# Expert tiles of two widths over one weight ring, with an fp32 down product for the narrow ones

### What does this kernel compute?

```python
def _L0_ffn_ref(x, router_w, router_b, gate_up_proj, gate_up_proj_bias, down_proj, down_proj_bias):
    logits = x @ router_w + router_b                    # x: 1250 x 512, 8 experts
    top_w, sel = jax.lax.top_k(logits, 2)
    top_w = jax.nn.softmax(top_w, axis=-1)
    ...
    def body(acc, params):                              # for each expert
        Wgu, bgu, Wd, bd, w_e = params                  # Wgu 512 x 2048, Wd 1024 x 512, fp32
        gate, up = jnp.split(x @ Wgu + bgu, 2, axis=-1)
        act = (up + 1.0) * gate * _sigmoid(1.702 * gate)
        return (acc + (act @ Wd + bd) * w_e[:, None], None)
x = x + gnn(layernorm(x)); x = x + ffn(layernorm(x))
```

### Which lines change?

Slots now count in units of 128: 27 units, cut into ten wide tiles (256 slots) and seven narrow ones (128 slots), still 17 tiles in all. Tiles 1, 3, 6, 8, 11, 13 and 16 are narrow. The routing arithmetic on VectorE gets longer, since it splits each expert's slots into wide and narrow tiles. Each tile still loads all twelve chunks of its expert. The ring has fourteen chunks and lies over memory that `x_in` and `xT` also use, so no weights are loaded before the routing is done. A gate/up chunk is now one transfer with runs of 1 KB, where it was two with runs of 512 bytes. Narrow tiles keep their activations in fp32 and multiply them with the raw fp32 down chunks, which are not converted. The gate/up banks are four, not three.

```diff
-SLOTS = 256
-SLOT_GROUPS = SLOTS // P
-MOE_TILES = (TOP_K * NODES - TOP_K) // SLOTS + EXPERTS
+UNITS = (TOP_K * NODES - TOP_K) // P + EXPERTS
+NARROW = EXPERTS - 1
+WIDE = (UNITS - NARROW) // 2
+MOE_TILES = WIDE + NARROW
+SLOTS = UNITS * P
+NARROW_AT = [(n + 1) * MOE_TILES // NARROW - 1 for n in range(NARROW)]
+WIDTH = [1 if k in NARROW_AT else 2 for k in range(MOE_TILES)]
...
-    RING = 6
-    AHEAD = 2
+    RING = 14
+    AHEAD = {2: 2, 1: 3}
+    SPLIT_IN = {2: {3: 0, 4: 1, 5: 2, 6: 3, 7: 4}, 1: {2: 0, 3: 1, 4: 2, 5: 3, 6: 4, 7: 5}}
...
-        pair_bank, turn_bank, down_bank, route_bank = bank[0:3], bank[3:5], bank[5:7], bank[7]
+        pair_bank, turn_bank, down_bank, route_bank = bank[0:3] + bank[7:8], bank[3:5], bank[5:7], bank[7]
...
+        x_in = ring_room[:, 8 * CHUNK:8 * CHUNK + TILES * D].rearrange("p (t d) -> p t d", t=TILES)
+        xT = ring_room[:].bitcast(F16)[:, 0:2 * KT * PAD].rearrange("p (a k n) -> p a k n", a=2, k=KT)
...
         def _(sp):      # load_weights: one chunk at a time, in order
...
-                    if c >= RING:
-                        sp.wait_ge(S["w_ready"], c - RING + 1)
+                    if i == DOWN and k >= 2:
+                        store_rows(k - 2)
+                    if c >= RING:
+                        j, n = divmod(c - RING, CHUNKS_OF)
+                        if WIDTH[j] == 1 and n >= I_T:
+                            sp.wait_ge(S["down_mm"], GROUPS_TO[j + 1])
+                        else:
+                            sp.wait_ge(S["w_ready"], converted(j, n) + 1)
...
-            load_weights(0, 0, 0, I_T)
-            sp.wait_ge(S["scattered"], 16 * 2 * TILES)
-            load_rows(0, 0)
-            load_weights(0, 0, I_T, CHUNKS_OF)
-            for k in range(1, MOE_TILES):
-                if k == 1:
-                    sp.wait_ge(S["tiles_known"], 1)
+            sp.wait_ge(S["tiles_known"], 1)
+            for k in range(MOE_TILES):
...
+                if k:
+                    load_rows(k, e)
+                load_weights(k, e)
+                if k == 0:
+                    sp.wait_ge(S["scattered"], 16 * 2 * TILES)
+                    load_rows(k, e)
...
         def _(pool):
-            pool.wait_ge(S["stored"], 16 * SLOT_GROUPS * (MOE_TILES - 1))
+            pool.wait_ge(S["w_ready"], converted(MOE_TILES - 1, I_T))
+            pool.wait_ge(S["stored"], 16 * GROUPS_TO[MOE_TILES - 1])
...
         def _(dve):
+            def rest_of(k):
+                for n in range(len(SPLIT_IN[WIDTH[k - 1]]) if k else I_T, CHUNKS_OF if WIDTH[k] == 2 else I_T):
+                    weights_lo(k, n)
...
             def gate(m):
...
+                out = gated[:, m % 2, 0:n] if WIDTH[k] == 2 else act_whole[:, k % 2, i, :]
+                dve.scalar_tensor_tensor(out, b[:, n:2 * n], cols[:, k % 2, 2, I_T + i:I_T + i + 1],
+                                         gated[:, m % 2, 0:n], ALU.add, ALU.mult).then_inc(S["act_ready"], 1)
             def act_rest(m):
+                if WIDTH[k] == 1:
+                    return
...
             for m in range(STEPS):      # ScalarE has the same order, with weights_hi and sigmoid
                 k, i = divmod(m, I_T)
                 gate(m)
-                tile, n = divmod(m - AHEAD, I_T)
-                if m >= AHEAD and n < DOWN:
-                    weights_lo(tile, I_T + n)
-                elif m >= AHEAD and tile + 1 < MOE_TILES:
-                    weights_lo(tile + 1, n - DOWN)
+                split = SPLIT_IN[WIDTH[k]] if k + 1 < MOE_TILES else {}
+                burst = i == AHEAD[WIDTH[k]] - 1
+                if burst and WIDTH[k] == 1:
+                    rest_of(k)
+                if i in split and i < I_T - 1:
+                    weights_lo(k + 1, split[i])
                 act_rest(m)
+                if burst and WIDTH[k] == 2:
+                    rest_of(k)
...
-                if i == AHEAD - 1 and k:
-                    for n in range(DOWN, I_T):
-                        weights_lo(k, n)
+                if i in split and i == I_T - 1:
+                    weights_lo(k + 1, split[i])
...
         def _(pe):
             def down(k):
+                if WIDTH[k] == 1:
+                    pe.wait_ge(S["act_ready"], (k + 1) * I_T)
+                    for i in range(I_T):
+                        c = k * CHUNKS_OF + I_T + i // 2
+                        if i % 2 == 0:
+                            pe.wait_ge(raw_in[c % RING], 16 * (c // RING + 1))
+                        ins = pe.matmul(down_bank[0][:], act_whole[:, k % 2, i, :],
+                                        raw[:, c % RING, i % 2 * D:(i % 2 + 1) * D], start=i == 0, stop=i == I_T - 1)
+                    ins.then_inc(S["down_mm"], 1)
+                    return
...
-                pe.wait_ge(S["w_ready"], k * CHUNKS_OF + i + 1)
-                if m >= 3:
-                    pe.wait_ge(S["act_ready"], m - 2)
+                pe.wait_ge(S["w_ready"], converted(k, i // 2 * 2 + 1) + 1)
+                if m >= 4:
+                    pe.wait_ge(S["act_ready"], m - 3)
+                wide = WIDTH[k] * P
                 for u in range(2):
-                    ins = split_matmuls(pe, pair_bank[m % 3][:, u * SLOTS:(u + 1) * SLOTS],
+                    ins = split_matmuls(pe, pair_bank[m % 4][:, u * wide:(u + 1) * wide],
...
-                if i == AHEAD - 1 and k:
+                if i == AHEAD[WIDTH[k]] - 1 and k:
                     down(k - 1)
```

More of the change, by code:

```diff
@@ L77 @@
 assert GROUP < FIELD and ECOLS % SORT_BLK == 0 and DST_HALF * 2 == NODES
-SLOTS = 256
-SLOT_GROUPS = SLOTS // P
-MOE_TILES = (TOP_K * NODES - TOP_K) // SLOTS + EXPERTS
-FAR = 16384.0
+UNITS = (TOP_K * NODES - TOP_K) // P + EXPERTS
+NARROW = EXPERTS - 1
+WIDE = (UNITS - NARROW) // 2
+assert 2 * WIDE + NARROW == UNITS
+MOE_TILES = WIDE + NARROW
+SLOTS = UNITS * P
+NARROW_AT = [(n + 1) * MOE_TILES // NARROW - 1 for n in range(NARROW)]
+WIDTH = [1 if k in NARROW_AT else 2 for k in range(MOE_TILES)]
+NUMBER = [NARROW_AT.index(k) if k in NARROW_AT else k - sum(n < k for n in NARROW_AT) for k in range(MOE_TILES)]
+FIRST_SLOT = [(2 * WIDE + NUMBER[k]) * P if WIDTH[k] == 1 else 2 * NUMBER[k] * P for k in range(MOE_TILES)]
+GROUPS_TO = [sum(WIDTH[:k]) for k in range(MOE_TILES + 1)]
+assert FIRST_SLOT[-1] == SLOTS - P
+FAR = 16384.0
+I_T = FF // P
+DOWN = I_T // 2
+CHUNKS_OF = I_T + DOWN
+NARROW_TO = [sum(w == 1 for w in WIDTH[:k]) for k in range(MOE_TILES + 1)]
+ZERO_W = 2 * D
 NROWS = 96
@@ L203, in prepare @@
         gu_rows = sb("gu_rows", [P, P])
[L204 removed]
+        zero_rows = sb("zero_rows", [P, ZERO_W])
         counts = log_count[:]
@@ L293, in _ @@
             flat_counts = counts.rearrange("p t n -> p (t n)")
-            for c in range(0, TILES * NODES, SLOT_GROUPS * D):
-                cn = min(SLOT_GROUPS * D, TILES * NODES - c)
+            for c in range(0, TILES * NODES, ZERO_W):
+                cn = min(ZERO_W, TILES * NODES - c)
                 sp.dma_start(flat_counts[:, c:c + cn], zero_rows[:, 0:cn]).then_inc(counts_zeroed, 16)
@@ L301, in _ @@
                              ).then_inc(counts_zeroed, 16)
[L302 to L305, removed]
+            for u in range(0, UNITS, 2):
+                n = min(2, UNITS - u)
+                sp.dma_start(rows_in[u * P:(u + n) * P, :].rearrange("(p j) d -> p (j d)", p=P),
+                             zero_rows[:, 0:n * D]).then_inc(cols_out, 16)
+            sp.wait_ge(rstd_ready, 1)
             cols = gu_cols[:].rearrange("p s (e i) -> p s e i", e=EXPERTS)
@@ L1430, in experts @@
         weightT = sb("weightT", [EXPERTS, PAD])
-        greater = sb("greater", [P, TILES, EXPERTS, EXPERTS])
-        equal = sb("equal", [P, TILES, EXPERTS, EXPERTS])
+        n_pairs = TILES * EXPERTS * EXPERTS
+        greater, equal = (rows[:].rearrange("p b j d -> p (b j d)")[:, a * n_pairs:(a + 1) * n_pairs]
+                          .rearrange("p (t a b) -> p t a b", t=TILES, a=EXPERTS) for a in range(2))
         before = sb("before", [P, EXPERTS, EXPERTS])
@@ L1444, in experts @@
         padded = sb("padded", [P, EXPERTS], I32)
[L1445 to L1448, removed]
+        whole_units = sb("whole_units", [P, 2, EXPERTS], I32)
+        units = sb("units", [P, EXPERTS])
+        parts_of = sb("parts_of", [P, 2, EXPERTS])
+        caps = sb("caps", [P, 2])
+        over = sb("over", [P, 2])
+        moved = sb("moved", [P, 2, EXPERTS])
+        tiles_of = sb("tiles_of", [P, 2, EXPERTS])
+        tiles_before = sb("tiles_before", [P, 2, EXPERTS, EXPERTS])
+        base = sb("base", [P, 2, EXPERTS])
+        stop_tile = sb("stop_tile", [P, 2, EXPERTS])
+        wide_slots = sb("wide_slots", [P, EXPERTS])
+        offset = sb("offset", [P, 2, EXPERTS])
+        step = sb("step", [P, EXPERTS])
+        beyond = sb("beyond", [P, TILES, EXPERTS])
         slot = sb("slot", [P, TILES, EXPERTS])
@@ L1460, in experts, with converted, wide_steps @@
         first_rows, second_rows = x_in, y
```

(159 more changed lines are left out.)

163 lines of the change are left out of this document (82 added, 81 removed).

### Where does the old version spend its time?

How to read it: one execution, slowest core, us unless ns; L and a number is a source line. 1 busy time by engine, 2 the same in 40 slices (tenths; PEclk the granted TensorE clock), 3 DMA queues, 4 the chain that set the end, 5 groups by cost and what they waited for, 6 DMA issues and landing times. The chain is left out here.

```text
span 2519.1 us, 52519 instructions
## 1 busy us (share of the span) xinstructions
PE 2215.0 (88%) x19967; PEld 1538.7 (61%) x19967; DVE 1792.9 (71%) x3720; ACT 1295.7 (51%) x1873; POOL 842.4 (33%) x495
## 2 busy tenths in 40 slices
PE   5667399999989999989999989999936999999995
PEld 2222167776467776467776457776423777777773
DVE  9999865557855557855557865557874777887774
ACT  7541466663256663256664256664212666666662
POOL 1010164444564445564445554445313000000003
PEclk9878599999999999999999999999955999999997
DMA  8100100001010001010001000001035777777775
GB/s 291 47 11 1 34 14 13 12 10 35 20 29 10 3 21 34 14 34 3 10 22 34 13 23 13 12 21 35 1 92 174 228 227 224 226 223 226 226 231 166
DMA packets 225801, 193.22 MB, mean 77 GB/s; under 512 B 16348, under 2 KB 180758, under 8 KB 225620
## 3 DMA queue, kind: packets, MB, share of 16 engines
q1 hardware_dynamic: 222420, 180.53, 23.3%
q0 software_dynamic: 3200, 10.24, 1.3%
HBM read 156.01 MB, written 25.70 MB: 72 GB/s over the span
## 5 line engine op out<-in xcount | busy, mean ns | idle before, releaser
L842 POOL TENSOR_TENSOR gnn_work<-gnn_work 128x1250 f16<-128x1250 f32 x160 | 409.5, 2569 | 469.6 <-ACT gnn_work L1149 469.6
L100 PE MATMUL moe_bank<-moe_rowsT,moe_w_gu 128*128 128x256 f16 x3264 | 366.8, 274 | 4.5 <-issue 3.1
L977 DVE CUSTOM_DVE_ANT_0 gnn_work<-gnn_psum,log_count 128x1250 f32<-128x1250 f32 x160 | 233.6, 1460 | 180.5 <-PE gnn_psum L100 171.7
L100 PEld LDWEIGHTS moe_bank<-moe_rowsT,moe_w_gu 128*128 128x128 f16 x3264 | 318.5, 98 | 51.0 <-issue 7.2
L100 PE MATMUL gnn_psum<-gnn_qk 128*128 128x512 f16 (+1 forms) x1440 | 280.1, 340 | 20.2 <-DVE gnn_best L977 16.1
L1141 ACT ACTIVATE gnn_work<-gnn_work,gnn_shift 128x1250 f32<-128x1250 f32 x160 | 213.4, 1334 | 160.0 <-DVE gnn_shift L980 160.0
L100 PE MATMUL gnn_psum<-gnn_v,gnn_pT 128*128 128x128 f16 x4800 | 292.1, 219 | 0.0
L100 PEld LDWEIGHTS gnn_psum<-gnn_v,gnn_pT 128*128 128x128 f16 x4800 | 274.4, 98 | 0.0
L100 PE MATMUL gnn_psum<-gnn_yT,gnn_w_qkv 128*128 128x512 f16 (+1 forms) x1152 | 215.1, 347 | 8.1 <-issue 8.1
L100 PE MATMUL gnn_psum<-gnn_w_o,gnn_work 128*128 128x512 f16 x960 | 215.7, 379 | 3.5 <-DVE gnn_work L1087 3.5
L100 PEld LDWEIGHTS gnn_psum<-gnn_qk 128*128 128x128 f16 x1440 | 132.5, 98 | 140.0 <-DVE gnn_best L977 21.6
(11 more groups left out here) (274 smaller groups left out, 3648.8 us busy)
## 6 DMA issues: line engine op xcount, KB each, us to landing
moe_raw<-in_L_ffn_gate_up_proj SPq DMA_DIRECT2D x272, 256.0 KB, 3.2
moe_raw<-in_L_ffn_down_proj SPq DMA_DIRECT2D x68, 512.0 KB, 4.4
slot_rows_in<-zero_rows SPq DMA_DIRECT2D x17, 512.0 KB, 11.9
moe_rows<-slot_rows_in SPq DMA_DIRECT2D x17, 512.0 KB, 5.3
slot_rows_out<-moe_o_rows SPq DMA_DIRECT2D x34, 256.0 KB, 4.3
gnn_raw<-in_L_gnn_m_w SPq DMA_DIRECT2D x8, 1024.0 KB, 5.2
log_count<-zero_rows SPq DMA_DIRECT2D x12, 512.0 KB, 14.8
gnn_raw<-in_L_gnn_wq SPq DMA_DIRECT2D x16, 256.0 KB, 2.9
```

What stands on the lines that cost most here:

```text
L100: ins = pe.matmul(out, stationary(a, k), moving(b, k), start=k == 0 and i == 0, stop=k == n_k - 1 and i == len(PASSES) - 1)
L842: pool.tensor_tensor(parts[:, t % NP, 1, 0:NODES], probs[:, t % NP, 0:NODES], parts[:, t % NP, 0, 0:NODES], ALU.subtract).then_inc(S["e_lo ...
L977: dve.tensor_tensor_reduce(probs[:, t % NP, 0:NODES], scores, log_count[:, t, :], 1.0, 2 * MASKED, ALU.add, ALU.max, slot).then_inc(S["bes ...
```

### What were the times without the change?

| | us |
|---|---|
| three executions | 2521.0, 2522.77, 2518.21 |
| median | 2521.0 |
| the profiled execution's own time | 2520.87 |
| span of its trace | 2519.1 |
| TensorE busy (88% of the span) | 2215.0 |
| VectorE busy (71%) | 1792.9 |
| ScalarE busy (51%) | 1295.7 |
| DMA: moved, mean | 193.22 MB, 77 GB/s |

### Did it help?

New time over old: 0.9655, so faster.

| | before | after |
|---|---|---|
| median us | 2520.95 (4 executions) | 2434.39 (4 executions, 2430.56 to 2435.56) |
| span of the trace, us | 2519.1 | 2433.8 |
| first gate/up matmul, us of the span | 1935.1 | 1944.2 |
| last down product ends, us of the span | 2494.3 | 2404.0 |
| TensorE busy, us | 2215.0 | 2115.1 |

The ratio is 0.9655, with a 95% interval from 0.964 to 0.967. The spans differ by 85.3 us. The expert tiles themselves went from 2494.3 - 1935.1 = 559.2 us to 2404.0 - 1944.2 = 459.8 us, 99.4 us less. The stretch ahead of them is 9.1 us longer and the tail behind them 29.8 us where it was 24.8.

What follows compares the result with a forecast made beforehand. TensorE was taken to bound the expert tiles; seven narrow tiles save 91 us, and 20 us are given back, 10 behind narrow tiles and 10 at the start: 2521 - 91 + 20 = 2450 us, between 2428 and 2482.

Steps and rivals of the forecast that it cites:

- TensorE would bound the tiles still: Expert tiles: TensorE still sets the pace, since VectorE needs only about 15 us in a narrow tile of 19.5 us.
- A narrow tile was put at 19.5 us: Expert tiles: a narrow tile takes 19.5 us, 13 us less than now; seven of them save 91 us.
- The mis-sized term: Gate/up of a narrow tile: 192 matmuls of 128 columns at 0.061 us each take 11.7 us.
- The eight fp32 matmuls: Down product of a narrow tile: eight fp32 matmuls of 512 columns at 0.9 us each, 7.2 us.
- 1.5 us were expected to be lost: After each narrow tile: the next tile's last two down chunks load late and conversions come in a burst; 10 us in all.
- the fourth bank: Gate/up banks: the fourth covers most of the delay behind a narrow tile, leaving 1.5 us each.
- The wide tiles were taken as unchanged: Expert tiles: only the seven narrow tiles save time; the sum holds no change for wide tiles.
- The start: Ahead of the tiles: lost early weight loads, DMA shared between weights and scatter, and longer routing cost another 10 us.
- The tail: Behind the last expert tile: the prediction gave it no term.
- The strongest way to the other side: Expert tiles: DMA stays at 229 GB/s, tiles keep nearly 32.5 us each, about 2528 us; chance of slower 0.04.
- three terms of the tiles: Expert tiles: 91 us saved by narrow tiles, no change in wide ones, 10 us given back behind narrow ones.

### Why was the prediction right?

The main cause of the 86.6 us gained is TensorE time taken out of seven of the seventeen expert tiles. TensorE sets the pace there before and after. A wide tile took it 32.55 us before, and a narrow one takes 18.0 us. With one narrow tile in place of seven, all else of the change kept, the kernel took 2512.0 us: six narrow tiles carry 77.6 us, and all the rest with the one tile left is worth 10.4 us against the kernel before.

Point by point:

- TensorE would bound the tiles still. Right: it was busy 50.75 of 51.90 us over a wide and a narrow tile, with VectorE at 40.20 and the DMA at a share of 0.81.
- A narrow tile was put at 19.5 us and measured at 18.0, which is 10 us more gain over seven tiles. The mis-sized term is the 128-column matmul, taken as 0.061 us, the busy time of 4800 such matmuls in the graph network over their count, and measured at 0.056 here; 192 of them are 10.7 us and not 11.7. The matmuls are no slower there. They run in groups of 30, and the recorded busy time of a group, 1.84 us, overlaps that of the next one, which starts 1.67 us after it; 1.67 / 30 = 0.056. The eight fp32 matmuls were put at 7.2 us and took 6.88, 0.86 us each, four times the 0.216 us (10.36 / 48) of a 512-column fp16 matmul in the wide tiles. The Trainium skill, FP8 and Floating Point Precision, section TensorE Precision Notes, has fp32 as four passes through the array; the trace agrees, 0.86 against 0.216.
- After each narrow tile 1.5 us were expected to be lost to down chunks that cannot load till the fp32 product is done, 10 us in all. The mechanism is there: the product ended at 2139.36 us, the next down chunk had landed at 2144.57, and ScalarE took it up at 2144.59. But TensorE had work in hand for most of that time. Behind narrow tiles it waited 1.1 to 1.2 us in three places, where one wide tile stands between two narrow ones, and 0.3 us in a fourth, 3.7 us in all. All its waits outside the steady period grew by 4.4 us, from 3.9 to 8.3, so this term was 5.6 us too large. Whether the fourth bank or the new order of conversions covers the rest was not tried.
- The wide tiles were taken as unchanged. A wide tile is 32.19 us in the kernel with one narrow tile in place of seven, 0.36 us shorter than before, 3.6 us for ten. In the changed kernel seven of the ten down products took 10.52 us and not 10.36, which takes 1.1 us of that back.
- The start was put at 10 us lost. The first gate/up matmul came 9.1 us later. In the trace after, the expert stage itself began 2.7 us later (GpSimd's first write to x at 1844.44 and not 1841.78). This differs from run to run of the same code up to there: the first transposes came at 1853.6 us, but with one narrow tile at 1850.9 as before, with 512-byte runs at 1850.0, and in the two other runs at 1853.2 and 1853.9. Up to the router's product 1.1 us of that was gained back, the longer routing lost 3.6, and the scatter took 3.6 us more: 33.2 us from its first issue to its last before, 36.8 after. It now shares the DMA with the weights of the first tile; that this is the cause was not tried. The remaining 0.4 us lies in the last landing and the loading and turning of the rows.
- The tail was missing from the sum. It is 29.8 us where it was 24.8. The last tile is short now, so the first gather was still being issued until 2407.8 us, and the second began 4.0 us behind the last down product and not 2.9. Its ten issues took 0.7 us longer. And 13.2 us and not 9.9 lie between its last issue and the end, in most part since its sums now wait for five node tiles at a time and not for two: all of the last five were still to do (3.40 us) when the last rows came, where a pair takes 1.4. The rest is that these rows came later after their issue.
- The strongest way to the other side was a DMA that could not pass 229 GB/s. It could: it moved 262 to 276 GB/s among the tiles. With the transfers cut back to 512-byte runs the kernel took 2436.0 us, the same within the intervals, at a DMA share of 0.87 and not 0.76. The price of this way, 2528 us, was also set too high by its own terms: a narrow tile moves about 6.8 MB, 29.7 us at 229 GB/s and not 32.5, which gives about 2511 us (an estimate).

The sum as measured: -101.6 us from seven narrow tiles, -3.6 from ten wide ones, +4.4 of waits and +1.4 of other terms, 1.1 of them the longer down products, make the -99.4 us of the tiles; with +9.1 ahead of them and +5.0 behind them the span is 85.3 us shorter. The prediction had -91, 0 and +10 in the tiles, +10 ahead and nothing behind, -71 us. The 2434.4 us lie within its range, 15.6 us below its 2450, and that it is no further off is partly luck, as its errors went both ways: three terms of the tiles were too careful, and the tail was forgotten.

Two further parts of the change turned out to matter in ways the sum did not ask about. The fp32 product is neither gain nor loss: with the narrow tiles converted and multiplied in three fp16 passes the kernel took 2437.0 us, TensorE having 11.4 us less to do and 11.9 us more to wait. The place of the narrow tiles is worth much: with all seven at the end the kernel took 2467.6 us, 33 us more. A narrow tile then took 25.5 us: its raw chunks, held in the ring till its fp32 product was done, kept the next loads from being issued, and the DMA swung between nothing and 313 to 377 GB/s.

### What carries over to other kernels?

When the engine that sets the pace works on padding, price the smaller tile from that engine's own rows, and then ask of every other engine what it needs per tile that did not shrink: here the weights of a narrow tile were as many as of a wide one, and a narrow tile ran at TensorE's pace, 18.0 us, with wide tiles between, but took 25.5 us with all seven in a row. A transfer rate read beside an idle share is a demand and not a limit: 229 GB/s stood at a share of 0.75, and the same runs of 512 bytes carried 256. Busy time over count is not the pace of a short group of matmuls, since the recorded end of a group can lie behind the start of the next: take the time from the start of a group to the start of the next. Put the tail in the sum: a shorter last tile hides less of what runs beside it.

### What did the runs show of the hardware?

A 128-column fp16 matmul took 0.056 us from start to start, each with a stationary operand of its own, in the expert tiles at a granted clock of 1.00 and in the graph network alike. An fp32 matmul of 512 columns with a 128 x 128 stationary operand stands in the trace as two instructions of 0.43 us. Gate/up transfers of 512 KB with runs of 1 KB carried the same load at a DMA share of 0.76 that transfers of 256 KB with runs of 512 bytes carried at 0.87.
